# Two stages of a graph network's second layer made one: edge messages kept in an on-chip ring, node sums and LayerNorm beside them

## Chip, cores and metric

The kernel runs on one core of a Trainium2 chip. The metric is the device time of one execution in microseconds (us). The engines are PE (matrix), DVE (vector), ACT (scalar), POOL (GpSimd) and SP (which here only issues DMAs). Memory on the chip is SBUF, and PSUM for PE's results.

## The reference

50,000 nodes with 128 values each, 25,000 edges with source and destination, sorted by destination. Two layers, each followed by a residual sum and a LayerNorm:

```python
# layer 0: messages, sums at the nodes, MLP with two BatchNorms
msg = relu(h[src] + edge_attr)
z = (1 + eps) * h + segment_sum(msg, dst, n)
z = relu(batchnorm(relu(batchnorm(z @ W1, g1, b1)) @ W2, g2, b2))
x = layernorm(x + z + h)
# layer 1: an MLP of the edge length makes weights of four paths
emb = exp(-0.5 * ((clip(r, 0, 1) - k / 7) * 7) ** 2) * 8 ** 0.5 * (r <= 1)   # k = 0..7
w = silu(silu(emb @ mlp_w0 + b0) @ mlp_w1 + b1) @ mlp_w2 + b2                # (E, 4, 32)
ss, vv = (s @ W_up0 / 32 ** 0.5)[src], (v @ W_up1 / 32 ** 0.5)[src]          # 32 and 32 x 3 values
m0, m1 = w0 * ss, w1 * ss * Y1
m2, m3 = w2 * vv, w3 * (vv . Y1) / 3 ** 0.5                                  # Y1 = 3 ** 0.5 * edge_vec / |edge_vec|
out = segment_sum([m0, m3 | m1, m2], dst, n) @ [W_out0 | W_out1] / 64 ** 0.5 / 16
x = layernorm(x + out)
```

All of it is float32.

## The kernel before

Nodes and edges lie in tiles of R = 125 rows; a chunk is TC = 4 tiles. There are NC = 100 node chunks and EC = 50 edge chunks. Each engine has a program of its own, written out in order; semaphores tie them together. A stage ends with all engines meeting, and most stages hold their own SBUF and PSUM tiles.

The stages: **set-up** (0 to 23 us) turns the edge lists and makes `loc`, the place of each edge within a node tile, and `slots`, the tile of edges at which a node tile begins. **Layer 0 sums** (29 to about 400 us): POOL gathers source rows (`gather_rows`, one indirect DMA for a tile), DVE adds the attributes and makes one-hot matrices by comparing `node_iota` with `loc` (L855), ACT writes the messages to a ring of RING = 40 tiles (L957), and PE multiplies one-hots with two neighbouring tiles of the ring (L923, 8 products a chunk). DVE also prepares the edge directions and embeddings `emb` here. **Layer 0's matrix stage** (to about 705 us), **its BatchNorm, residual and LayerNorm** (to 967 us), which writes `x_after_layer0` to memory.

**Edge stage of layer 1** (`for a in range(EC + 5)`, from 968 us). POOL gathers x1 rows (L1458). DVE copies a piece of `emb`, PE turns it (L1478), ACT copies it back (L1541). PE makes the two hidden layers (L1483, L1490), ACT applies Silu (L1545, L1549) and rounds (L1553), DVE takes the rest (L1585). PE turns the gathered rows (L1497), makes the path weights from rounded and rest parts (L1504), the up product (L1511), DVE multiplies both (`products`, L1594), PE multiplies by the output matrices (`outputs`, L1519), and DVE combines with the edge directions (`combine`, L1606 to L1618) into `mo`. SP stores `mo` to the tensor `msg` in memory. The output matrices are applied to the edges' messages, ahead of the sums.

**Skipped slow path.** If the edges do not fit the ring's assumptions, `slow_i` is 1 and another way is taken. For these inputs it is 0, and each engine branches over it. `slow_path(1)` stands between the two last stages. `either(eng, program)` reads `slow_i` and takes one of two programs.

**Node stage of layer 1** (from about 1306 us). SP loads messages from `msg` into the ring and x1 rows in quads of four chunks. Of the G = 8 one-hot groups of a chunk, DVE makes 5 (L1732) and POOL makes POOL_HOT = 3 (L1692). PE aggregates (L1713) into one of four PSUM banks, DVE adds x1 (L1746), and `Norm` does the LayerNorm: `moments` (L1245) for each chunk, and for each quad `halves`, `square`, `variance`, ACT's `root` (Sqrt, L1279), `invert` (L1286), `offset`; ACT scales (L1303, four instructions a chunk) and issues the stores (L1317). DVE runs `norm.dve_run` with the one-hot of chunk c, the sum of chunk c - 2 and the norm's steps behind it; ACT scales eight chunks behind.

Of the kernel before, what the change touches and what calls it, by code (L numbers as in the profile page):

```python
# [19 lines left out]
I32 = mybir.dt.int32  # L20
# [91 lines left out]
def gnn_kernel(nc, x, src, dst, edge_attr_128, edge_attr_3, edge_weight, eps, W1, g1, b1, W2, g2, b2,  # L112
# [32 lines left out]
    with root:  # L145
# [37 lines left out]
        emb = sb("emb", [R, ET, NB])  # L183
# [27 lines left out]
        k_i = sb("k_i", [R, NB], I32)  # L211
        k_f = sb("k_f", [R, NB])
        ew = sb("ew", [R, ET])
        xc = sb("xc", [R, ET])
        mask = sb("mask", [R, ET])
# [14 lines left out]
        with ExitStack() as ctx:  # L230
# [5 lines left out]
            next_e, ew_e = sb("next_e", [ROWS, 2, R]), sb("ew_e", [ROWS, 2, R])  # L236
# [15 lines left out]
            p_ids, p_ew, p_eps, p_row0 = pb("p_ids"), pb("p_ew"), pb("p_eps"), pb("p_row0")  # L252
# [3 lines left out]
            s_ew, s_vec, s_load = sem("edge_weights_loaded"), sem("edge_vectors_loaded"), sem("inputs_loaded")  # L256
# [6 lines left out]
            s_ew_t, s_vec_t = sem("edge_weights_transposed"), sem("edge_vectors_transposed")  # L263
# [5 lines left out]
            with nc.Block() as block:  # L269
# [13 lines left out]
                def _(pool):  # L283
# [8 lines left out]
                    pool.iota(k_i[:, :], [[1, NB]], base=0, channel_multiplier=0).then_inc(s_iota, 1)  # L292
# [18 lines left out]
                def _(pe):  # L311
# [27 lines left out]
                    pe.wait_ge(s_ew, 16)  # L339
                    for h in range(2):  # L340
                        mm = pe.transpose(p_ew[0:R, h * ROWS:(h + 1) * ROWS], ew_e[:, h, :], ident[0:ROWS, 0:ROWS])
                    mm.then_inc(s_ew_t, 1)
# [8 lines left out]
                def _(act):  # L351
# [4 lines left out]
                    load(ew_e[:, :, :], edge_rows(edge_weight), s_ew)  # L356
# [3 lines left out]
                def _(dve):  # L360
# [27 lines left out]
                    dve.tensor_copy(k_f[:, :], k_i[:, :])  # L388
# [26 lines left out]
                    dve.wait_ge(s_ew_t, 1)  # L415
                    dve.tensor_copy(ew[:, :], p_ew[0:R, 0:ET])
# [241 lines left out]
        with layer0:  # L658
# [17 lines left out]
            s_embx, s_embe = sem("exponent_ready"), sem("exp_done")  # L676
# [15 lines left out]
            with nc.Block() as block:  # L692
# [92 lines left out]
                def _(dve):  # L785
# [18 lines left out]
                    def embedding_arguments():  # L804
                        ch.step(dve.tensor_scalar(xc[:, :], ew[:, :], 0.0, 1.0, ALU.max, ALU.min))
                        ch.step(dve.tensor_scalar(xc[:, :], xc[:, :], float(NB - 1), None, ALU.mult))
                        ch.step(dve.tensor_scalar(mask[:, :], ew[:, :], 1.0, float(NB) ** 0.5, ALU.is_le, ALU.mult))

                    def embedding_exponents():
                        ch.step(dve.tensor_tensor(emb[:, :, :], xc[:, :].unsqueeze(2).to_broadcast([R, ET, NB]),  # L810
                                                  k_f[:, :].unsqueeze(1).to_broadcast([R, ET, NB]), ALU.subtract))
                        dve.tensor_tensor(emb[:, :, :], emb[:, :, :], emb[:, :, :], ALU.mult).then_inc(s_embx, 1)

                    def directions():
# [4 lines left out]
                                          ALU.mult)  # L819

                    def embeddings():
                        dve.wait_ge(s_embe, 1)
                        dve.tensor_tensor(emb[:, :, :], emb[:, :, :], mask[:, :].unsqueeze(2).to_broadcast([R, ET, NB]),
                                          ALU.mult)

                    def weights():
# [10 lines left out]
                        dve.tensor_scalar(w_up[:, :], w_up[:, :], float(MUL) ** -0.5, None, ALU.mult)  # L837
                        c_out = float(2 * MUL) ** -0.5 / 16.0
# [35 lines left out]
                    def program(slow):  # L874
                        ch.n = 0
                        blank_weights()
                        if slow:
                            direction_norms()
                            embedding_arguments()
                            embedding_exponents()  # L880
                            directions()
                            embeddings()
# [904 lines left out]
```

## Time and profile before

| what | value |
|---|---|
| median of 3 runs | 1578.02 us (1575.37 to 1588.29) |
| profiled execution | 1582.16 us, its span 1580.5 us |
| instructions in the span | 27761 |
| PE, DVE busy | 1207.6 us (76%), 1129.0 us (71%) |
| POOL, ACT busy | 1022.5 us (65%), 817.7 us (52%) |
| mean granted TensorE clock | 0.896 of full speed |
| edge stage and node stage of layer 1 with the end | 968.4 to 1580.5 us |

The span runs from the first to the last instruction of one execution; the run's own time lies a little above it. The shares of busy time are means over stages with different limits, so they bound nothing by themselves. Line numbers are those of the kernel before. "Idle before" is the time in which the engine did nothing ahead of an instruction, with what ended it; "issue" means that nothing the profile shows was waited for. A matmul's end is modelled: one instruction may overlap the next, so occupancy is read from start to start.

### The profile page before, as it was taken

The page shows a single profiled execution, that of the slowest core. Times are in us where ns is not written, and L with a number is a line of the kernel's source. Part 1 is how long each engine was busy: PE and PEld are TensorE (multiplying, and loading weights), DVE is VectorE, ACT ScalarE, POOL GpSimd, SP SyncE. Part 2 cuts the span into 40 slices and gives each one's busy share as a digit, 9 for nine tenths or more (in the row PEclk, how much of TensorE's full clock was granted, in tenths as well). Part 3 has the DMA queues.
Part 4 walks back from the last instruction along what each step waited for, and adds up shares of the span by engine and source line. Part 5 has one row for each costly group of instructions (what it writes and reads, how often), then busy time and mean ns, then how long its engine had stood idle before and what let it go on. Part 6 is the DMA issues. An engine that isn't in the chain of part 4 may idle for free. (4 is left out here: it accounts for less than half of the span.)

```text
span 1580.5 us, 27761 instructions
## 1 busy us (share of the span) xinstructions
PE 1207.6 (76%) x7718; PEld 1040.7 (66%) x7718; DVE 1129.0 (71%) x2557; ACT 817.7 (52%) x1690; POOL 1022.5 (65%) x943
## 2 busy tenths in 40 slices
PE   3789999989799999963443333999888866888882
PEld 1789989889577777753433332776666646777772
DVE  4557856655599999986777660666556655999993
ACT  0122322222578888863877773454444420676666
POOL 5888888882345555533333334888888847999991
PEclk9999999999799999996655555999999997999997
DMA  3999999993334444329999972233333329999994
GB/s 76 155 203 245 204 202 213 206 210 104 124 123 135 140 140 137 119 73 249 331 305 307 298 230 76 68 94 82 81 82 81 81 77 186 237 275 274 274 263 130
DMA packets 273460, 272.25 MB, mean 172 GB/s; under 512 B 38103, under 2 KB 254840, under 8 KB 267090
## 3 DMA queue, kind: packets, MB, share of 16 engines
q1 hardware_dynamic: 175185, 173.79, 46.7%
q0 software_dynamic: 36000, 51.67, 11.8%
q10 hardware_dynamic: 62155, 45.31, 9.2%
q8 instruction: 62, 1.02, 0.3%
q14 instruction: 58, 0.48, 0.1%
HBM read 167.85 MB, written 102.40 MB: 171 GB/s over the span
## 5 line engine op out<-in xcount | busy, mean ns | idle before, releaser
L1303 ACT ACTIVATE norm_o<-norm_u,norm_nb,norm_var 125x128 f32<-125x128 f32 x800 | 317.0, 479 | 39.3 <-issue 37.8
L225 POOL DMA_INDIRECT xg<-in_x_dram,src_all x200 | 288.9, 1444 | 71.6 <-issue 71.6
L1458 POOL DMA_INDIRECT x1g<-x_after_layer,src_all x200 | 256.3, 1282 | 71.5 <-issue 70.9
L1692 POOL TENSOR_SCALAR hot<-node_iota,loc 125x125 f32<-125x125 f32 x300 | 230.6, 788 | 28.5 <-POOLq L168 20.3
L1713 PE MATMUL p_agg<-message_ring,hot 125*125 x1600 | 203.8, 282 | 50.5 <-issue 32.2
L1713 PEld LDWEIGHTS p_agg<-message_ring,hot 125*125 125x125 f32 x1600 | 186.2, 191 | 68.1 <-issue 68.1
L923 PE MATMUL p_agg<-message_ring,hot 125*125 x1600 | 195.8, 277 | 16.5 <-DVE hot L855 16.5
L1397 PE MATMUL p_r<-ident,r 128*125 128x128 f32 x400 | 94.4, 430 | 143.9 <-POOL r L1371 130.4
L923 PEld LDWEIGHTS p_agg<-message_ring,hot 125*125 125x125 f32 x1600 | 187.3, 192 | 16.8 <-issue 16.8
L1397 PEld LDWEIGHTS p_r<-ident,r 128*125 128x125 f32 x400 | 87.3, 306 | 151.1 <-issue 99.6
L1094 POOL TENSOR_TENSOR zt_rest<-zt_in,zt_rounded 128x500 fp32r<-128x500 f32 x75 | 120.4, 1606 | 85.8 <-ACT zt_rounded L1135 85.8
L1245 DVE BATCH_NORM_STATS2 norm_st<-norm_u 125x6 f32<-125x128 f32 x800 | 172.0, 277 | 3.6
L1141 ACT ACTIVATE hid<-p_h,shift,scale 128x500 f32<-128x500 f32 x200 | 142.8, 765 | 36.6 <-PE p_h L1108 36.6
L1180 DVE TENSOR_TENSOR hid_rest<-hid,hid_rounded 128x1000 fp32r<-128x1000 f32 x100 | 161.3, 1613 | 0.1
L1371 POOL TENSOR_SCALAR r<-yt,scale,shift 128x500 f32<-128x500 f32 x75 | 56.8, 758 | 156.0 <-DMA yt<-z_transposed 146.3
L1594 DVE TENSOR_TENSOR m<-p_up,wq 128x500 f32<-128x500 f32 x100 | 63.2, 673 | 121.7 <-PE p_up L1511 118.2
L957 ACT ACTIVATE message_ring<-xg 125x512 f32<-125x512 f32 x50 | 31.5, 630 | 228.4 <-DVE xg L849 228.4
L931 PE MATMUL p_gram<-z 125*128 125x129 f32 x800 | 109.5, 280 | 30.6 <-DVE z L868 30.6
L931 PEld LDWEIGHTS p_gram<-z 125*128 125x128 f32 x800 | 98.3, 194 | 35.0 <-DVE z L868 35.0
L855 DVE TENSOR_TENSOR hot<-node_iota,loc 125x1000 f32<-125x1000 f32 x100 | 119.2, 1193 | 0.0
L1409 DVE SCALAR_TENSOR_TENSOR norm_u<-p_r,x2s 125x512 f32<-125x512 f32 x100 | 68.4, 684 | 70.0 <-PE p_r L1397 56.9
L849 DVE TENSOR_TENSOR xg<-xg,attr 125x512 f32<-125x512 f32 x50 | 34.4, 689 | 97.6 <-DMA xg<-in_x_dram,src_all 95.5
(210 smaller groups left out, 2518.7 us busy)
## 6 DMA issues: line engine op xcount, KB each, us to landing
xs<-in_x_dram SPq DMA_DIRECT2D x25, 896.0 KB
x2s<-in_x_dram SPq DMA_DIRECT2D x25, 896.0 KB
x_after_layer<-norm_o POOLq DMA_DIRECT2D x25, 896.0 KB, 9.9
x3s<-x_after_layer SPq DMA_DIRECT2D x25, 896.0 KB
out_dram<-norm_o ACTq DMA_DIRECT2D x25, 896.0 KB
z_transposed<-zt SPq DMA_DIRECT2D x75, 250.0 KB, 8.1
zt_in<-z_transposed SPq DMA_DIRECT2D x75, 250.0 KB, 2.7
z_transposed<-y ACTq DMA_DIRECT2D x75, 250.0 KB, 2.3
```

What stands on the lines that cost most here:

```text
L225: pool.indirect_dma_start(out=xg[k % ES][:, j, :], out_offset=None, in_=x, in_offset=bass.IndirectOffsetOnAxis(ap=src_all[:, k * TC + j:k ...
L923: mm = pe.matmul(p_agg[c % 2][0:R, j * D:(j + 1) * D], hot[c % 3][:, 2 * j + k, :], ring[:, k:k + RING, :][:, bass.ds(at[j], 1), :] .rearr ...
L931: pe.matmul(p_gram[:, 0:D + 1], z[c % 4][:, j, 0:D], z[c % 4][:, j, 0:D + 1], start=False, stop=False, skip_group_check=True)
L1094: pool.tensor_tensor(z_lo[b % 4][:, :], z_in(n, b), z_hi[b % 4][:, :], ALU.subtract)\
L1141: ins = act.activation(hid[b % 4][:, h, :], p_h[b % 2][h][:, 0:CN], ACT.Relu, bias=shift1[:, h:h + 1], scale=scale1[:, h:h + 1])
L1180: dve.tensor_tensor(hid_lo[b % 4][:, :, :], hid[b % 4][:, :, :], hid_hi[b % 4][:, :, :], ALU.subtract).then_inc(h_lo_ready, 1)
L1245: ins = dve.bn_stats(self.st[b // QD][:, b % QD * TC + j, :], self.u[b][:, j, :])
L1303: ins = act.activation(self.o[h][:, b % QD, j, :], self.u[b][:, j, :], ACT.Identity, bias=self.nb[h][:, g:g + 1], scale=self.var[h][:, g:g ...
L1397: mm = pe.transpose(p_r[b % 4][0:R, j * D:(j + 1) * D], r[b // QD][:, :, b % QD * TC + j], ident[:, :])
L1458: pool.indirect_dma_start(out=xg[k % ES][:, j, :], out_offset=None, in_=x1_dram, in_offset=bass.IndirectOffsetOnAxis(ap=src_all[:, k * TC ...
L1692: ins = pool.tensor_scalar(hot[c % 4][:, g, :], node_iota[0:R, :], loc[:, t, k:k + 1], None, ALU.is_equal)
L1713: mm = pe.matmul(p_agg[c % 4][0:R, j * D:(j + 1) * D], hot[c % 4][:, 2 * j + k, :], ring[:, k:k + RING, :][:, bass.ds(at[j], 1), :] .rearr ...
```

## The change

The edge stage and the node stage of layer 1 become one stage of STEPS = EC + 13 = 63 steps. In step a, with k = a - 4:

- POOL gathers edge chunk a and makes the last one-hot group (of eight) for node chunks 2a - 13 and 2a - 12. DVE makes the other seven. Three one-hot buffers stand where four stood.
- PE: turn(k), outputs(k - 1), hidden layer, path weights and up product of k, aggregation of chunks 2a - 15 and 2a - 14.
- ACT: copy of the turned rows, Silu, scale of 2a - 26, path weights, scale of 2a - 25 and store, root of a quad.
- DVE: norm steps and sum of 2a - 17, one-hot, combine(k - 1), norm steps and sum of 2a - 16, products(k), one-hot, rest of the hidden layer.
- `combine` writes into the ring in SBUF; the first tile is copied behind the last (`mirror`, every tenth chunk). SP only loads x1 quads. `msg` is written in the slow case alone.
- PSUM holds two aggregation banks where four stood; hidden layers and turned rows share one bank, `p_xt`.

The embedding is held transposed (`emb_t`, 64 rows by 25 x 125) from set-up on: eight loads put the edge lengths there, layer 0's sums stage makes the embedding in five parts (DVE and ACT in odd and even steps from 37 and 40), and the factor of 8 ** 0.5 goes into `w_mlp0`. The turn of the embedding in the edge stage goes. Directions move from step 37 to 33, weights from 45 to 35. `slow_path(1)` now follows the joined stage, and a separate stage that only the slow case enters follows that.

```diff
-                    load(ew_e[:, :, :], edge_rows(edge_weight), s_ew)
+                    for n in range(NB):
+                        load(emb_t[n::NB, :, :], edge_weight.rearrange("(i j p) -> j i p", j=G, p=R), s_ew)
...
+                    def embedding_exponents(g):
+                        part = emb_t[:, g * EMB_STEP:(g + 1) * EMB_STEP, :]
+                        ch.step(dve.tensor_scalar(far[:, :, :], part, 1.0, 1e4, ALU.is_gt, ALU.mult))
+                        ch.step(dve.tensor_scalar(part, part, 0.0, 1.0, ALU.max, ALU.min))
+                        ch.step(dve.tensor_scalar(part, part, float(NB - 1), center[:, 0:1], ALU.mult, ALU.subtract))
+                        ch.step(dve.tensor_tensor(part, part, far[:, :, :], ALU.add))
+                        dve.tensor_tensor(part, part, part, ALU.mult).then_inc(s_embx, 1)
...
+            HOTS, EDGE_HOT = 3, 1
+            STEPS = EC + 13
+            def chunk_at(a, lag):
+                return [c for c in (2 * a - lag, 2 * a - lag + 1) if 0 <= c < NC]
...
+                    def one_hot(c):
+                        wait_reuse(pool, a_done, c - HOTS + 1)
+                        for g in range(G - EDGE_HOT, G):
+                            t, k = c * TC + g // 2, g % 2
+                            ins = pool.tensor_scalar(hot[c % HOTS][:, g, :], node_iota[0:R, :],
+                                                     loc[:, t, k:k + 1], None, ALU.is_equal)
+                        ins.then_inc(p_ready, 1)
+                        for a in range(STEPS):
+                            if 0 <= a < EC:
+                                gather(a)
+                            if not slow:
+                                for c in chunk_at(a, 13):
+                                    one_hot(c)
...
+                    def turn(k):
+                        pe.wait_ge(g_done[k % ES], (k // ES + 1) * (16 * TC))
+                        wait_reuse(pe, t_copied, k)
+                        done = min(k + 4, EC)
+                        pe.wait_ge(r_h1, (done + 1) // 2)
+                        pe.wait_ge(r_h2, done // 2)
...
+                    def aggregate(c):
+                        chunks = min(c // 2 + 2 + c % 2, EC)
+                        pe.wait_ge(o_ready, c + 1)
+                        pe.wait_ge(p_ready, c + 1)
+                        pe.wait_ge(c3, chunks)
+                        pe.wait_ge(mirrored, (chunks - 1) // RC + 1)
+                        wait_reuse(pe, norm.u_ready, c - 1)
...
+                            if 0 <= k < EC:
+                                turn(k)
+                            if 0 <= k - 1 < EC:
+                                outputs(k - 1)
+                            if a < EC:
+                                (hidden1 if a % 2 else hidden0)(a // 2, k)
+                            if 0 <= k < EC:
+                                path_weights(k)
+                                up(k)
+                            if not slow:
+                                for c in chunk_at(a, 15):
+                                    aggregate(c)
...
+                            scaled = [] if slow else chunk_at(a, 26)
+                            if 0 <= k < EC:
+                                turned(k)
+                            if a < EC:
+                                (hidden2 if a % 2 else hidden1)(a // 2)
+                            for c in scaled[:1]:
+                                norm.scale(act, c // S, c % S)
+                            if 0 <= k < EC:
+                                path_weights(k)
+                            for c in scaled[1:]:
+                                norm.scale(act, c // S, c % S)
+                                norm.store(act, c // S, c % S)
+                            if not slow:
+                                for c in chunk_at(a, 20)[1:]:
+                                    norm.root(act, c // S, c % S)
...
-                        out_m = mo[i % EP][:, c * TC:(c + 1) * TC, :]
+                        at = k % RC * TC
+                        out_m = ring[:, at:at + TC, :]
...
+                    def nodes(c):
+                        for f, lag in ((norm.offset, 5), (norm.invert, 4)):
+                            if 0 <= c - lag < NC:
+                                f(dve, (c - lag) // S, (c - lag) % S)
+                        if 0 <= c < NC:
+                            total(c)
+                        for f, lag in ((norm.halves, 1), (norm.moments, 0), (norm.square, 1), (norm.variance, 2)):
+                            if 0 <= c - lag < NC:
+                                f(dve, (c - lag) // S, (c - lag) % S)
...
+                            if not slow:
+                                nodes(2 * a - 17)
+                                for c in chunk_at(a, 13)[:1]:
+                                    one_hot(c)
+                            if 0 <= k - 1 < EC:
+                                combine(k - 1, slow)
+                                if not slow and (k - 1) % RC == 0:
+                                    mirror(k - 1)
+                            if not slow:
+                                nodes(2 * a - 16)
+                            if 0 <= k < EC:
+                                products(k)
+                            if not slow:
+                                for c in chunk_at(a, 13)[1:]:
+                                    one_hot(c)
+                            if a % 2 and a < EC:
+                                rest_of_hidden(a // 2)
```

## Rows read from the trace of the kernel before

**Rows 1.** Busy time by stage: window, length, busy (instructions) of each engine, clock, DMA.

```profile
600.00:694.00 94.00, 94.00 (x408) 73.91 (x408) 94.00 (x103) 81.37 (x134) 53.43 (x33) 1.00 0.37 116
...
1000.00:1284.00 284.00, 255.33 (x1524) 197.82 (x1523) 175.32 (x364) 128.73 (x225) 229.42 (x180) 1.00 0.31 84
...
1306.00:1550.00 244.00, 202.04 (x1586) 184.59 (x1587) 227.87 (x775) 142.22 (x372) 230.56 (x300) 0.97 1.05 249
1550.00:1580.50 30.50, 1.78 (x16) 1.58 (x15) 5.48 (x26) 20.64 (x54) 0.00 (x0) 0.61 0.50 135
```

**Rows 2.** Costliest groups on the page (busy us, mean ns of one | idle before, releaser).

```profile
L225 POOL DMA_INDIRECT xg<-in_x_dram,src_all x200 | 288.9, 1444 | 71.6 <-issue 71.6
L1458 POOL DMA_INDIRECT x1g<-x_after_layer,src_all x200 | 256.3, 1282 | 71.5 <-issue 70.9
L1692 POOL TENSOR_SCALAR hot<-node_iota,loc 125x125 f32<-125x125 f32 x300 | 230.6, 788 | 28.5 <-POOLq L168 20.3
...
L855 DVE TENSOR_TENSOR hot<-node_iota,loc 125x1000 f32<-125x1000 f32 x100 | 119.2, 1193 | 0.0
...
L1732 DVE TENSOR_TENSOR hot<-node_iota,loc 125x625 f32<-125x625 f32 x100 | 80.0, 802 | 9.5 <-issue 9.5
```

**Rows 3.** Waits of POOL in 960 to 1306 us: total, times, longest.

```profile
POOL x1g L1458 <- issue: 70.9, 198, 10.9
```

**Rows 4.** Timeline of DVE in the node stage: start, length, what.

```profile
1450.48 0.80 DVE L1732 TENSOR_TENSOR hot<-node_iota,loc 125x625 f32<-125x625 f32 x1
...
1459.84 0.80 DVE L1732 TENSOR_TENSOR hot<-node_iota,loc 125x625 f32<-125x625 f32 x1
```

**Rows 5.** Timeline at the edges of the last two stages.

```profile
968.40 0.30 DVE L1622 MEMSET emb_in<- 125x128 f32 x2 [20.10 <-PEq L168]
...
998.75 0.28 DVE L1618 TENSOR_TENSOR mo<-p_o,gr 125x128 f32<-125x128 f32 x1
...
1322.16 0.69 DVE L1746 TENSOR_TENSOR norm_u<-x3s,p_agg 125x512 f32<-125x512 f32 x1 [10.51 <-DMA x3s<-x_after_layer]
...
1553.06 0.69 DVE L1746 TENSOR_TENSOR norm_u<-x3s,p_agg 125x512 f32<-125x512 f32 x1 [0.34 <-ACT norm_o L1303]
...
1573.70 2.06 ACTq L1317 DMA_DIRECT2D out_dram<-norm_o  x2
```

**Rows 6.** Timeline of DVE in an edge chunk.

```profile
1102.54 1.26 DVE L1594 TENSOR_TENSOR m<-p_up,wq 128x500 f32<-128x500 f32 x2 [2.63 <-PE p_up L1511]
...
1105.97 0.67 DVE L1585 TENSOR_TENSOR h_rest<-h,h_rounded 128x500 fp32r<-128x500 f32 x1
```

**Rows 7.** Timeline of PE in an edge chunk.

```profile
1099.56 0.48 PE L1504 MATMUL p_w<-h_rounded,w_mlp_rounded 128*128 128x500 f32 x1
...
1101.01 1.00 PE L1511 MATMUL p_up<-xt,w_up 128*128 128x500 f32 x2
1101.84 1.04 PE L1519 MATMUL p_o<-w_outA,m 128*125 128x128 f32 x8
...
1103.59 0.27 PE L1478 MATMUL p_m<-ident,emb_in 125*128 125x125 f32 x1
...
1105.47 0.65 PE L1497 MATMUL p_xt<-ident,x1g 125*128 125x125 f32 x4
```

**Rows 8.** Timeline of PE in layer 0, aggregation and what follows it.

```profile
199.99 1.91 PE L923 MATMUL p_agg<-message_ring,hot 125*125 x16
201.74 1.06 PE L931 MATMUL p_gram<-z 125*128 125x129 f32 x8
```

**Rows 9.** Timeline of ACT: a table load, and work after a store's issue.

```profile
143.85 1.28 ACT L974 ACT_TABLE_LOAD   x1
145.14 0.37 ACT L974 ACTIVATE nrm<-nrm 125x200 f32<-125x200 f32 x1
...
1453.30 3.19 ACT L1303 ACTIVATE norm_o<-norm_u,norm_nb,norm_var 125x128 f32<-125x128 f32 x8 [1.71 <-issue]
```

**Rows 10.** Timeline of DVE, first instruction of layer 0.

```profile
29.03 0.17 DVE L786 MEMSET zero<- 125x132 f32 x1 [6.25 <-PEq L168]
```

More of the change, by code:

```diff
@@ L338, in _ @@
                     pe.matmul(p_eps[:, 0:1], ones[0:1, :], eps_in[:, :], start=True, stop=True).then_inc(s_epsmm, 1)
[L339 to L342, printed above, removed]
+                    pe.wait_ge(s_center, 1)
+                    pe.matmul(p_eps[0:G * NB, 1:2], center_f[:, :], ones[0:1, 0:1], start=True, stop=True)\
+                        .then_inc(s_center_t, 1)
                     pe.wait_ge(s_vec, 16)
@@ L1454, in _, with gather @@
                 def _(pool):
-                    for k in range(EC):
+                    def gather(k):
                         wait_reuse(pool, t_done, k - ES + 1)
@@ new lines, in program @@
+                    def program(slow):
+                        pe.wait_ge(wl_ready, 1)
+                        for a in range(STEPS):
+                            k = a - 4
+                            if 0 <= k < EC:
[10 more added lines that the diff above has]
+                                    aggregate(c)
@@ L1628, in _, with mirror @@
-                    for i in range(2):
-                        embedding(i)
-                    for a in range(EC + 5):
-                        if 0 <= a - 4 < EC:
-                            products(a - 4)
-                        if 0 <= a - 5 < EC:
-                            combine(a - 5)
-                        if a % 2 and a < EC:
-                            rest_of_hidden(a // 2)
-                        if a % 2 and a + 3 < EC:
-                            embedding(a // 2 + 2)
+                    def mirror(k):
+                        dve.wait_ge(c3, k + 1)
+                        dve.tensor_copy(ring[:, RING, :], ring[:, 0, :]).then_inc(mirrored, 1)
@@ L1640, in gnn_kernel @@
+                    either(dve, program)
         slow_path(1)
@@ L1673, in program @@
-                    def program(slow):
-                        for a in range(NC + 8):
-                            if not slow and a % QD == 0 and a // QD < EPAIRS:
-                                messages(a // QD)
-                            if 0 <= a - 8 < NC:
-                                load_quad(sp, xs, x1_tiles, x_load, norm.u_ready, (a - 8) // S, (a - 8) % S)
-                                if slow:
-                                    load_quad(sp, ax, agg_tiles, s_load, norm.u_ready, (a - 8) // S, (a - 8) % S)
@@ L1698, in _ @@
-                @block.tensor
-                def _(pe):
-                    def aggregate(c):
-                        _, at = nc.values_load_multi_w_load_instructions(
-                            slots[0:1, c * TC:(c + 1) * TC], engines=(mybir.EngineType.PE,), min_val=0,
-                            max_val=RING - 1,
-                            skip_runtime_bounds_check_because="a place in the ring, made on the chip from compares")
-                        pe.wait_ge(o_ready, c + 1)
-                        pe.wait_ge(d_ready, c + 1)
-                        i = (min(c // 2 + 2 + c % 2, EC) - 1) // 2
-                        pe.wait_ge(m_load[i % RP], loads_before(i))
-                        wait_reuse(pe, norm.u_ready, c - 3)
-                        for j in range(TC):
-                            for k in range(2):
-                                mm = pe.matmul(p_agg[c % 4][0:R, j * D:(j + 1) * D], hot[c % 4][:, 2 * j + k, :],
-                                               ring[:, k:k + RING, :][:, bass.ds(at[j], 1), :]
-                                               .rearrange("p a d -> p (a d)"), start=(k == 0), stop=(k == 1))
-                        mm.then_inc(a_done, 1)
-                    def program(slow):
-                        if not slow:
-                            for c in range(NC):
-                                aggregate(c)
-                    either(pe, program)
```

305 lines of the change are left out of this document (139 added, 166 removed).

## The prediction

> **What bounds the kernel now.** I read the busy time by stage first. The change touches the last two stages: the edge stage of layer 1 (from 968.4 us to about 1303) and the stage that adds the messages to the nodes and normalises (1306 to 1580.5). The reader is to see two stages with different limits [rows 1]. In 1000 to 1284 PE is busy 255 of 284 us, POOL, DVE and ACT 229, 175 and 129; in 1306 to 1550 DVE is busy 228 of 244 us and PE 202. What paces the edge stage is POOL although PE looks fuller: 200 gathers of 1.282 us [rows 2], each with 0.30 us of issue in front ((70.9 - 10.9) / 197) [rows 3], so 4 x 1.58 = 6.3 us for a chunk of 4 tiles; 45 of these are the 284 us. The node stage is paced by DVE: four node chunks take from 1450.48 to 1459.84 = 9.36 us, 2.34 a chunk [rows 4]. Between the stages lies a cold start: the node stage begins at about 1306, and its first sum starts at 1322.16, after 10.5 us of waiting for its rows [rows 5]. Both stages with the end take 1580.5 - 968.4 = 612.1 us.
>
> **The change, part by part.** The two stages become one, in which a full step makes one edge chunk and handles two node chunks; there are 50 and 100 of them. In place of the sum of two limits stands the largest engine's work of both, so I add up each engine's work for a step.
>
> DVE. From the first product at 1102.54 to the start of the rounding rest at 1105.97 are 3.43 us (two products, the five operations of combine); the rest, 0.67 us, falls to every second chunk, 0.34 [rows 6]. The copy of the embedding goes. That is 3.77. A node chunk was 2.34, but DVE now makes 7 of 8 one-hot groups and not 5: a column costs (1193 - 802) / 375 = 1.04 ns [rows 2], so 250 more are 0.26; 2.60 a chunk, 5.20 a step. Sum 8.97 us. The five mirror copies are nothing beside that.
>
> PE. Start to start, since its ends are modelled: path weights 1099.56 to 1101.01 = 1.45, up 0.83, outputs 1101.84 to 1103.59 = 1.75 [rows 7]. The four transposes are 0.65 with their end, which overlaps what follows as that of the outputs does; 0.45. The two small MLP products I estimate from the same forms: eight short instructions every second chunk as half an output group (0.44), two long ones as half of up (0.42). That is 5.34; the transpose of the embedding goes. An aggregation takes 199.99 to 201.74 = 1.75 us where PE never waits [rows 8], two are 3.50. Sum 8.84 us.
>
> POOL. Four gathers, 6.3, and two one-hot groups of 0.788 [rows 2], 1.58. Beside DVE's one-hots in the first layer the mean gather is 1.444 us and not 1.282 [rows 2]: 0.65 a step more. Sum 8.5 us. POOL's order is new: gather(a), then the groups for chunks 2a-13 and 2a-12, and the second waits for the aggregation of chunk 2a-15. Behind that wait the next four gathers are queued. PE's transposes want those only four steps later, over 30 us, so the wait costs nothing; without that cover it would cost POOL's distance to PE, up to 0.5 us a step.
>
> ACT. Its 128.7 us in 45 steps are 2.86, less some 0.13 for the embedding's copy, 2.73; its node part is (142.2 + 20.6) / 100 = 1.63 a chunk, 3.26 a step [rows 1]. New are table loads: Silu and Sqrt now alternate, with one Sqrt in two steps, so two loads in two steps. A load takes 1.28 us from 143.85, and the Sqrt behind it starts at 145.14: 1.3 a step [rows 9]. The stores' issue held ACT for 1.71 us once in four node chunks [rows 9], 0.85 a step. Sum 8.15 us. Its order can cost about 0.8 a step more, where it waits for PE's hidden product with node work queued behind; the load ahead of Silu falls into that wait.
>
> The Trainium skill, "ScalarE: Activation LUTs" (What ACT_TABLE_LOAD costs), gives each switch a load of about 1283 ns and a DRAIN of about 1380 ns, and asks to batch calls by table set, which speaks against this change. By its figures ACT would stand at an estimated 9.5 us a step and the sum below would be some 28 to 32 us higher. The trace agrees on the load and shows no such gap behind it.
>
> So DVE 8.97, PE 8.84, POOL 8.5, ACT 8.2: nearly level, and the largest is the floor. The friction's lower bound is nothing: in 600 to 694, in layer 0's matrix stage, DVE and PE are both busy 94.0 of 94.0 us, so two level engines can feed each other without loss [rows 1]. The upper bound comes from the order: a quad's square root stands at the end of ACT's step, and DVE's reciprocal at the very start of its next; DVE's products want ACT's path weights, which stand behind a scale; PE's outputs want those products. Added up from the durations above, each of these has between 0 and about 1 us to spare, so a late ACT costs up to 1 us a step. I take 0.2, near to the level engines' row: 9.2 us, and keep 8.97 and 10.
>
> The 50 loads and 50 stores of the message tensor go. In full flow no engine waited for them, so they are worth nothing beyond the cold start that is counted below.
>
> The joined stage then. The first combine ends at 999.03 [rows 5], three more at 6.3 make 1018, plus 2 for the branch now ahead of the first gather and 2 for the first aggregations: 1022, which is 53.6 us. Then 46 full steps of 9.2 = 423. Seven node chunks remain, 7 x 2.60 = 18. From the last sum to the last store's issue it was 1553.06 to 1573.70, 20.6 us with 13 chunks to scale; now about 10 x 1.63 = 16. The end stays 1580.5 - 1573.7 = 6.8 [rows 5]. The skipped slow path stood between the stages; now it stands at the end with a second skipped block. Two such blocks and a boundary held DVE for 6.25 us between set-up and layer 0 [rows 10]; I take 5. The sum is 522.4 against 612.1: 89.7 us less.
>
> Layer 0 and set-up. The embedding is now made transposed: 25 DVE operations of 625 columns instead of six of 200 and 1600, about 8 us more DVE work, and five exponentials for one. The stage is paced by its gathers ((1.444 + 0.36) x 4 = 7.2 us an edge chunk [rows 2]), and DVE has room beside them; if that cover fails it costs 8. In the set-up eight small loads now stand ahead of the edge vectors on ACT's queue; those are wanted some 15 us later. Their wait and the earlier weights are hidden too. Together -1 to +8, taken as 0.
>
> **The number.** The profiled execution took 1582.2 us (span 1580.5), 4 more than the median of 1578.0. 1582.2 - 89.7 = 1492.5, and against the median 1488.3. I say 1489 us, 5.6% less.
>
> **Rivals.**
> (1) The engines lose to each other: ACT's step ends late, DVE's reciprocal waits for it, PE's outputs follow. For it: four sums within 10% and a chain with little slack. Against: the 94.0 of 94.0 [rows 1]. Steps of 9.8 to 10.5; at 10.2 it is 46 us more, 1535, at 10.5 1549.
> (2) Each table switch holds ACT for a second span as long as the load: ACT 8.15 + 1.28 = 9.4, with half of its waits 9.8 a step, 28 us more: 1517. Against: the Sqrt that starts right behind its load [rows 9]. This is the cited page's rule.
> (3) Slower than before: POOL becomes the bound, as its gathers are stretched by a DVE that is busy nearly all the time. At a mean gather of 2.4 us a step is 4 x (2.4 + 0.3) + 1.6 = 12.4, 147 us more: 1636. The gain is gone at a step of 11.15 us, a mean gather of 2.1. Against: 0.16 us of stretch in the first layer [rows 2]. The Trainium skill's "GPSIMD Engine Reference" (Key points) says that GpSimd contends for its SBUF interfaces with DVE instructions that have two SBUF inputs, as the one-hots are; the stretch agrees.
> (4) The floor is lower, since summed rows hold small overlaps: 8.8 a step and an end cheaper by 5 us: 1466.
> (5) It does not overlap as it says: the node work trails, and the two parts stand one after the other. Then only the cold start goes, about 20 us, and DVE's larger share costs 100 x 0.26 = 26: 1584. The order written out speaks against it.
>
> **How the numbers follow.** Forecast, steps of 8.97 to 9.7: 0.61; (1) 0.18; (2) 0.06; (3) 0.06; (4) 0.06; (5) 0.03. The range goes from (4) to the upper end of (1), 1466 to 1548. A measurement of this kernel tells about 1% from no change. Faster by over 1% are the forecast, (1), (2) and (4): 0.91; within 1% is (5), 0.03; slower is (3), 0.06.
>
> **What would show it.** In the middle of the joined stage the first products of successive edge chunks stand 9.2 us apart; DVE and PE are both busy above 95%; the mean gather is 1.4 to 1.5 us; ACT has some 50 table loads of 1.28 us with nothing behind them; the clock is granted in full. What DVE waits there is small and names ACT's square root or path weights. The joined stage with the end is some 520 us, and layer 0 as long as before. I am wrong if DVE idles over 1 us a step, if the mean gather is above 2 us, or if the clock falls.

## The result and the profile after

The changed kernel takes 1490.67 us (median of 4 runs, 1486.49 to 1494.93) against 1583.15 us for the kernel before on the same chip (4 runs). The ratio of the times is 0.9418, with a 95% interval of 0.9356 to 0.948: 5.8% faster. It ran again among the experiments (6 runs): 1488.92 us, ratio 0.9416 (0.936 to 0.9472). The forecast was 1489 us. The profiled execution took 1493.94 us, its span 1492.3 us. Of a kernel among the experiments, e_three_less, two of six runs took 1484 us, over 1.5% more than its fastest; its ratio goes by the other four.

First the busy time by stage of the kernel after, in the columns of [rows 1]. The stretches are: the start of the joined stage up to the end of the fourth `combine`, the 46 steps behind it, most of layer 0, and a stretch out of the middle of the 46 steps.

```profile
968.00:1031.25 63.25, 40.18 (x186) 30.03 (x187) 21.89 (x40) 17.78 (x27) 46.04 (x36) 0.74 0.46 84
1031.25:1445.98 414.73, 410.00 (x2970) 361.59 (x2968) 406.48 (x1075) 301.79 (x596) 297.55 (x262) 1.00 0.59 134
...
50.00:400.00 350.00, 317.39 (x2779) 312.13 (x2779) 235.99 (x293) 86.63 (x158) 265.12 (x181) 0.99 0.82 190
1060.00:1400.00 340.00, 339.50 (x2456) 299.44 (x2456) 333.34 (x887) 261.91 (x513) 260.09 (x229) 1.00 0.63 142
```

Two stages with one bound each [rows 1] have become one in which PE is busy 339.5 and DVE 333.3 of 340 us. The 46 steps take 414.7 us, 9.02 us each. To take this stretch out of a trace, look for its boundary instructions. Here these are the last operation of `combine` (L1693) for the 4th and the 50th edge chunk and the last store's issue (the last sum, L1714, starts at 1461.57); they answer to [rows 5].

```profile
1030.97 0.28 DVE L1693 TENSOR_TENSOR message_ring<-p_o,gr 125x128 f32<-125x128 f32 x1
...
1445.73 0.28 DVE L1693 TENSOR_TENSOR message_ring<-p_o,gr 125x128 f32<-125x128 f32 x1
...
1479.33 1.43 ACTq L1313 DMA_DIRECT2D out_dram<-norm_o  x2
```

The groups of POOL and of DVE's one-hots on the page, in the columns of [rows 2]:

```profile
L1465 POOL DMA_INDIRECT x1g<-x_after_layer,src_all x200 | 278.3, 1391 | 73.5 <-issue 73.2
L1476 POOL TENSOR_SCALAR hot<-node_iota,loc 125x125 f32<-125x125 f32 x100 | 68.1, 682 | 75.4 <-PE p_agg L1576 73.2
L1704 DVE TENSOR_TENSOR hot<-node_iota,loc 125x875 f32<-125x875 f32 x100 | 106.1, 1061 | 3.4 <-PE p_agg L1576 3.4
```

The layer 1 gathers were stretched from 1282 to 1391 ns, DVE's wider one-hot takes 1061 ns (the forecast's 802 + 260 is 1062), and POOL waits for aggregations for 73.2 us in all, time that it has to spare, as it needs 8.1 us of a step. Last, two steps of the joined stage on ACT (start, length, what, idle before):

```profile
1200.87 0.68 ACT L1609 ACTIVATE h<-p_xt,b_mlp 128x500 f32<-128x500 f32 x1 [1.74 <-PE p_xt L1523]
...
1206.42 1.28 ACT L1275 ACT_TABLE_LOAD   x1
1207.72 0.22 ACT L1275 ACTIVATE norm_var<-norm_var 125x16 f32<-125x16 f32 x1
1207.84 0.57 ACT L1618 ACTIVATE xt<-p_xt 128x500 f32<-128x500 f32 x1
1208.43 1.28 ACT L1604 ACT_TABLE_LOAD   x1
```

The square root starts 0.02 us behind its table load; 40 such loads stand in the joined stage, 1283 ns each.

### The profile page after: what moved, and what is told of

It reads as the page before. It is cut to its first block and busy times, and to the rows that moved or that the text cites. A ratio compares the mean times of both kernels' runs of the same rounds, so it can differ in the third digit from the quotient of the medians.

```text
span 1492.3 us, 27536 instructions
## 1 busy us (share of the span) xinstructions
PE 1179.1 (79%) x7693; PEld 1037.1 (69%) x7693; DVE 1162.8 (78%) x2555; ACT 857.3 (57%) x1707; POOL 885.1 (59%) x743
## 3 DMA queue, kind: packets, MB, share of 16 engines
q10 hardware_dynamic: 63609, 46.01, 10.1%
## 5 line engine op out<-in xcount | busy, mean ns | idle before, releaser
L1299 ACT ACTIVATE norm_o<-norm_u,norm_nb,norm_var 125x128 f32<-125x128 f32 x800 | 321.0, 481 | 12.7 <-DVE norm_nb L1289 9.4
L1465 POOL DMA_INDIRECT x1g<-x_after_layer,src_all x200 | 278.3, 1391 | 73.5 <-issue 73.2
L916 PE MATMUL p_agg<-message_ring,hot 125*125 x1600 | 197.0, 278 | 15.7 <-DVE hot L853 15.7
L1576 PE MATMUL p_agg<-message_ring,hot 125*125 x1600 | 189.2, 276 | 10.3 <-DVE norm_u L1714 6.3
L1241 DVE BATCH_NORM_STATS2 norm_st<-norm_u 125x6 f32<-125x128 f32 x800 | 173.0, 279 | 4.4
L1476 POOL TENSOR_SCALAR hot<-node_iota,loc 125x125 f32<-125x125 f32 x100 | 68.1, 682 | 75.4 <-PE p_agg L1576 73.2
L1704 DVE TENSOR_TENSOR hot<-node_iota,loc 125x875 f32<-125x875 f32 x100 | 106.1, 1061 | 3.4 <-PE p_agg L1576 3.4
```

The source lines that it names most:

```text
L916: mm = pe.matmul(p_agg[c % 2][0:R, j * D:(j + 1) * D], hot[c % 3][:, 2 * j + k, :], ring[:, k:k + RING, :][:, bass.ds(at[j], 1), :] .rearr ...
L1241: ins = dve.bn_stats(self.st[b // QD][:, b % QD * TC + j, :], self.u[b][:, j, :])
L1299: ins = act.activation(self.o[h][:, b % QD, j, :], self.u[b][:, j, :], ACT.Identity, bias=self.nb[h][:, g:g + 1], scale=self.var[h][:, g:g ...
L1465: pool.indirect_dma_start(out=xg[k % ES][:, j, :], out_offset=None, in_=x1_dram, in_offset=bass.IndirectOffsetOnAxis(ap=src_all[:, k * TC ...
L1576: mm = pe.matmul(p_agg[c % 2][0:R, j * D:(j + 1) * D], hot[c % HOTS][:, 2 * j + k, :], ring[:, k:k + RING, :][:, bass.ds(at[j], 1), :] .re ...
L1704: dve.tensor_tensor(hot[c % HOTS][:, 0:G - EDGE_HOT, :], node_iota[0:R, :].unsqueeze(1).to_broadcast(shape), loc[:, c * TC:(c + 1) * TC, : ...
```

## The experiments

All ran in 5 rounds beside the kernel before, in three groups (before: 1577.92, 1577.21 and 1580.04 us). The interval of a ratio is about half a per cent to either side, so a difference of less than 8 us between two experiments isn't told by their times. The step is told more sharply by the trace: the time from the 4th to the 50th `combine`, over 46, and the same from the 9th to the 41st, the middle 32. Two profiles of the same kernel gave 9.010 and 9.017 (middle: 9.043 and 9.066) and a third, with only the start changed, 9.009; so 0.05 us counts as no difference. Each difference is against the changed kernel.

| kernel | us, median | ratio (95%) | step, us | middle 32 |
|---|---|---|---|---|
| e_after, unchanged | 1488.92 | 0.9416 (0.936-0.9472) | 9.010 | 9.043 |
| e_embonly | 1577.89 | 0.9996 (0.9965-1.0027) | | |
| e_msgs | 1492.16 | 0.9454 (0.9404-0.9503) | 9.011 | 9.057 |
| e_late | 1489.1 | 0.9452 (0.9405-0.9498) | 9.009 | 9.057 |
| e_early | 1487.01 | 0.9416 (0.9367-0.9466) | 8.996 | 9.042 |
| e_dve8 | 1494.67 | 0.9458 (0.941-0.9507) | 9.152 | 9.199 |
| e_pool2 | 1496.02 | 0.949 (0.9445-0.9536) | 9.084 | 9.174 |
| e_nosqrt | 1485.85 | 0.9394 (0.9341-0.9447) | 8.963 | 8.987 |
| e_pe_less | 1484.08 | 0.9384 (0.9335-0.9432) | 8.990 | 9.053 |
| e_dve_less | 1480.68 | 0.9362 (0.9321-0.9403) | 8.907 | 8.978 |
| e_both_less | 1480.75 | 0.9377 (0.9332-0.9421) | 8.823 | 8.939 |
| e_three_less | 1470.9 | 0.9279 (0.922-0.9339) | 8.612 | 8.685 |

**e_after: the changed kernel again.**

> The changed kernel as it is, as the yardstick for the kernels that run beside it. Both theories: 1486 to 1495 us, 0.94 of the kernel before, and edge chunks 9.0 us apart in full flow, as in its first profile (50 last operations of combine from 1003.8 to 1445.7 us, the last 46 steps 9.02 us each).

It gave 9.010 us a step and the ratio of the first measurement.

**e_embonly: the kernel before with the transposed embedding alone** (all of the diff ahead of the joined stage, and the old edge stage with these lines for its own turn of the embedding):

```diff
-                        pe.wait_ge(r_tc, i + 1)
+                        wait_reuse(pe, r_h1, i)
...
-                                           emb_t[i % 2][:, :],
+                                           emb_t[:, i, :],
```

> The kernel before with the transposed embedding alone (set-up, layer 0 and the edge stage without the turn of the embedding; two stages as before, three POOL groups). The forecast put this part at nothing, -1 to +8 us. Theory overlap: within 5 us of the kernel before. Theory embedding: it carries 10 us or more of the gain.

The ratio is 0.9996. The gain is the joined stage's alone, and the embedding's extra DVE work in layer 0 is hidden. It is 12.8 us and not the forecast's 8: in 50 to 400 us DVE is busy 235.99 us in the kernel after (236.06 in e_embonly), where it was busy 223.15 before:

```profile
50.00:400.00 350.00, 316.81 (x2787) 312.18 (x2785) 223.15 (x273) 85.96 (x155) 262.13 (x181) 0.99 0.90 192
```

**e_msgs: the 50 message stores put back** into SP's queue between its loads, with the ring's reuse waiting for them; nothing reads what they store.

```diff
+                        work += [(2 * i + 6.5, 1, i) for i in range(EPAIRS)]
...
+                            wait_reuse(dve, m_store[k // 2 % RP], k // 2 // RP * 32)
```

> The 50 stores of messages to memory are put back into the joined stage (SP issues them from the ring, combine also waits for them); nothing reads them. The forecast priced the message traffic at nothing. Theory overlap (the gain is the joining itself): within 4 us of the changed kernel. Theory traffic (part of the gain is the 12.8 MB of stores that went): 10 us or more longer.

The same step to 0.002 us, with 169 GB/s in the middle where 142 were, and DVE busy 333.6 of the 340 us.

So the stores' traffic is worth nothing, as forecast. The 50 loads of the messages were not put back, so that they too were worth nothing is not shown. That the gain is the overlap follows from the step itself: an edge chunk took 6.3 us in one stage and its two node chunks 2 x 2.34 in the next, 11.0 us together, and now 9.02; over 46 steps these are 91 us.

**e_late and e_early: the start of the joined stage.** e_late makes SP hold its first x1 loads until a gathered chunk is turned. e_early does this too, and POOL gathers three chunks ahead of its branch.

```diff
+                        sp.wait_ge(t_done, 1)
...
+                    for a in range(3):
+                        gather(a)
                     either(pool, program)
```

> SP waits for the first turned edge chunk before it issues the loads of x1 quads. In the changed kernel six loads of 448 KB stand in the DMA queues when the first gathers are issued, and the fourth gather took 9.95 us to land instead of 3 to 5. Theory contention at the start: the first chunk is turned 5 to 6 us earlier and the whole is 4 to 6 us shorter, with steps of 9.0 as before. Theory none: the node work's first sum waits for its rows instead and the time is the same or up to 5 us longer.

> Nothing left out. GpSimd issues the gathers of the first three chunks of the joined stage ahead of its branch on the flag, and SyncE holds the stage's x1 loads until the first gathered chunk is turned. If the 4.6 us from the end of the stage before to the first gather are the branch and the code behind it, the first gather starts 2 to 4 us sooner, and the whole kernel ends 2 to 4 us sooner (0.15 to 0.3%: 1484 to 1487 us), at the edge of what can be measured. If they are the way from stage to stage itself, nothing changes.

In POOL's timeline the last store of the stage before and the first gather stand side by side; first before, then after, then e_early:

```profile
957.33 1.05 POOL L1312 DMA_DIRECT2D x_after_layer<-norm_o  x2 [5.10 <-ACT norm_o L1303]
969.25 1.75 POOL L1458 DMA_INDIRECT x1g<-x_after_layer,src_all  x1 [10.87 <-issue]
```

```profile
958.61 1.06 POOL L1308 DMA_DIRECT2D x_after_layer<-norm_o  x2 [5.09 <-ACT norm_o L1299]
975.55 1.34 POOL L1465 DMA_INDIRECT x1g<-x_after_layer,src_all  x1 [15.89 <-issue]
```

```profile
952.84 1.06 POOL L1308 DMA_DIRECT2D x_after_layer<-norm_o  x2 [5.09 <-ACT norm_o L1299]
964.76 1.34 POOL L1465 DMA_INDIRECT x1g<-x_after_layer,src_all  x1 [10.87 <-issue]
...
980.73 1.07 PE L1538 MATMUL p_xt<-ident,x1g 125*128 125x125 f32 x4 [0.86 <-ACT h L1613]
```

The way from stage to stage is 10.87 us of POOL's idle time; the branch ahead of the first gather makes it 15.89. So the branch, with the code behind it, costs 5.0 us and not the 2 of the forecast (4.4 to 5.0 in the eleven profiles that have it), and moving the gathers ahead of it gives all of it back. The last operation of the 50th `combine` then starts 478.0 us after that last store's issue, where it took 482.3 in e_after and 487.1 in the profile after. These two are the same kernel, and the part on the start below says what parts them; e_after is the one that e_early compares with. The timed difference, 1.9 us, lies within the noise, so the gain is shown in the trace alone.

In e_early and e_late the first chunk's turn waits for ACT's hidden layer (`<-ACT h`, the last row), not for its rows: the four steps of hidden layers that stand ahead of it run at a low clock (0.59 in 975 to 1002 of the kernel after). e_late's first turn came 11.4 us after its first gather and not the 14.5 of e_after, but nothing was gained: its fourth `combine` ended 71.5 us after that store's issue, against 68.1 in e_after and 72.6 in the profile after. Its first aggregation had to wait 4.82 us for POOL, as the part on the start shows.

**e_dve8 and e_pool2: the eighth one-hot group moved.** In e_dve8 DVE makes all eight, in e_pool2 POOL makes two.

```diff
-            HOTS, EDGE_HOT = 3, 1
+            HOTS, EDGE_HOT = 3, 0        (e_dve8, with POOL's one_hot and its wait left out)
+            HOTS, EDGE_HOT = 3, 2        (e_pool2)
```

> DVE makes all eight one-hot groups and POOL none: 125 columns more a chunk, 0.13 us, 0.26 a step on DVE, and 1.3 us a step less on POOL. Theory PE: DVE goes from about 8.75 to 9.0, so the step stays within 0.05 us and the time within 4 us. Theory DVE: the step rises by 0.26 to 9.27, 12 to 13 us more. If POOL's place in the ring of waits mattered, the time would fall.

> POOL makes two of the eight one-hot groups and DVE six: 0.26 us a step less on DVE, two more operations a step on POOL, 1.3 to 1.6 us. POOL stood at 6.6 + 4 x ... : gathers (1.39 + 0.30) x 4 = 6.8 and now four groups of 0.65 to 0.8 = 2.6 to 3.2, 9.4 to 10.0 us a step, over PE's 9.0. Theory PE with POOL next: POOL becomes the bound, step 9.4 to 10.0, 18 to 46 us longer. Theory DVE: the step falls to 8.8 or stays, and the time with it.

One group more on DVE (0.26 us a step) costs 0.14 to 0.16 us a step, so DVE bounds there. One fewer doesn't help, for POOL takes over, at 9.1 to 9.2 us and not the 9.4 to 10.0 that was expected. Its groups in 1060 to 1400 in e_pool2 are busy 206.7 and 91.2 us with 43.4 us ahead of them, 341 of 340 us:

```profile
L1465 POOL DMA_INDIRECT x1g<-x_after_layer,src_all x150 | 206.7, 1378 | 41.7 <-issue 41.7
L1476 POOL TENSOR_SCALAR hot<-node_iota,loc 125x125 f32<-125x125 f32 x148 | 91.2, 628 | 1.7
```

In the times, neither is told apart from the changed kernel; the traces alone put one group on POOL as the best of the three.

**e_nosqrt: ScalarE without table switches.** The last LayerNorm's square root becomes a copy.

```diff
-                    act.activation(self.var[h][:, :], self.var[h][:, :], ACT.Sqrt)
+                    act.activation(self.var[h][:, :], self.var[h][:, :], ACT.Copy)
```

> Leaves out the square root of the last LayerNorm (ACT copies the variance instead), so the two table loads in two steps go and only Silu's table is used. Theory PE: ACT's 1.3 us a step is spare, the step stays at 9.0; only the end gains 1 to 3 us. Theory ACT chain (the reciprocal at the head of DVE's step waits for a late ACT, rival 1 and 2 of the forecast): the step falls by 0.1 to 0.3 us, 5 to 14 us in all.

ACT's busy time falls from 265.5 to 218.0 of 340 us, 1.26 us a step, and the step by 0.05. The loads are hidden here.

**e_pe_less, e_dve_less, e_both_less, e_three_less: who sets the step.** After the result my theory was that PE sets it, for PE is busy 340 of 340 us in e_after and the chain of the middle is all PE. The rival was the forecast's floor, DVE. The first edit leaves out PE's third path-weight product (0.46 us a step), the second two of DVE's seven groups (0.52 us), the third both, the fourth also the square root.

```diff
-                            for n, (w, v) in enumerate(((wm_hi, h2_hi), (wm_hi, h2_lo), (wm_lo, h2_hi))):
+                            for n, (w, v) in enumerate(((wm_hi, h2_hi), (wm_hi, h2_lo))):
...
-                        shape = [R, G - EDGE_HOT, R]
+                        shape = [R, G - EDGE_HOT - 2, R]
```

> Leaves out the third product of the path weights (the weights' rest times the rounded hidden layer), so the path weights lack that part: 2 of 6 long instructions on PE in each step, 0.46 us. Theory PE (the joined stage is bound by PE at 9.0 us a step, DVE has 0.2 to 0.3 us to spare): the step falls to DVE's 8.75, by 0.25 us, in all 10 to 14 us less than the changed kernel. Theory DVE (the forecast's floor: DVE bounds at 8.97 and PE follows): the step stays at 9.0 and the time within 3 us. Theory friction (waits between engines make the step): anything between, with DVE idle growing by what PE gives back.

> Left out: two of the seven one-hot groups that VectorE makes of each node chunk of layer 1 (TensorE multiplies two of the other groups in their place), so VectorE loses about 2 x 0.26 = 0.52 us of its 8.9 us per step and no other engine gains work. The forecast's floor (VectorE's work sets the step): the step of 9.01 us falls by up to 0.5 us, to 8.5 us, or until TensorE's 8.85 to 9.0 us bound it. TensorE as the bound: no change, 9.0 us. Both nearly level, and a ring through both engines: a small gain, 8.85 to 8.95 us, 1480 to 1486 us in all.

> Left out: the two one-hot groups of VectorE (0.52 us per step) and the third path-weight product of TensorE (0.46 us per step) together. VectorE alone as the bound: the same step as with the two groups alone left out. Two level engines of which each holds the step when the other is relieved: neither alone gave much, and both together give 0.35 to 0.5 us per step, so 8.5 to 8.65 us and 1463 to 1470 us in all. A fixed rhythm of neither (the waits from engine to engine round the ring of a chunk): still 8.9 to 9.0 us.

> The same two left out, and the square root of the last LayerNorm's variances replaced by a copy, so that ScalarE loads no function tables there (about 1 us per step less work on it). ScalarE as third behind the two: with both relieved its 8.1 us and POOL's gathers are next, and without the table loads the step falls by another 0.1 to 0.3 us. Tables that hide in the waits of ScalarE: no more than the 0.05 us that the copy gave alone.

My theory fell: 0.46 us off PE gave 0.02 or less. The forecast's held. Of 0.52 us off DVE only 0.07 to 0.10 came back, because PE's floor lies that close behind. In e_dve_less PE hardly waits, and its turns of successive chunks stand 8.72 and 9.14 us apart, 8.93 on average:

```profile
1198.58 0.59 PE L1534 MATMUL p_xt<-ident,x1g 125*128 125x125 f32 x4
1207.30 0.59 PE L1534 MATMUL p_xt<-ident,x1g 125*128 125x125 f32 x4
...
1216.44 0.59 PE L1534 MATMUL p_xt<-ident,x1g 125*128 125x125 f32 x4
```

Both edits together gave 0.10 to 0.19, not the 0.35 to 0.5 that two level engines would give. Something third was nearly level with them. The waits of e_both_less in 1060 to 1400 name it (total, times, longest):

```profile
ACT h L1609 <- PE p_xt L1523: 34.0, 19, 2.1
ACT xt L1618 <- PE p_xt L1534: 31.1, 18, 3.5
...
DVE norm_var L1282 <- ACT norm_var L1275: 7.5, 19, 0.4
...
PE p_xt L1515 <- ACT xt L1618: 3.8, 14, 0.3
```

In e_pe_less PE had waited 6.3 us, in 20 pieces, for DVE's sums (L1714) alone. With both relieved, DVE waits for ACT's square root and PE for ACT's copy, though ACT itself waits 65 us for PE. That is a ring, and the chain of waits of e_both_less shows it whole, from one Silu of the second hidden layer to the next, two steps later:

```profile
1207.96 0.69 ACT h L1609
...
1213.51 1.28 ACT L1275
...
1214.81 0.22 ACT norm_var L1275
1215.02 0.48 ACT xt L1618
...
1215.64 1.12 PE p_xt L1515 x8
...
1225.70 0.69 ACT h L1609
```

ACT runs from its Silu through a scale, the path weights, a second scale, the table load and the root to the copy of the next turned rows, 7.54 us to the copy's end. PE's hidden product waits for that copy, and a full step of PE and one hidden product more lie ahead of the next Silu. The ring takes 17.74 us for two steps, 8.87 each (8.823 over the 46). In the kernel after, the same path is 1200.87 to 1208.41 on ACT and 10.1 us on PE, 8.9 a step. e_three_less takes the 1.28 us load out of it, and there the step falls by 0.21 to 0.25 us, where the same edit alone gave 0.05.

## Why the prediction was right, and where it was off

**The mechanism held.** A full step costs the largest engine's work of both stages, and the rest hides under it. e_msgs and e_embonly say that neither the stores saved nor the transposed embedding brings time.

**The floor.** The forecast was 8.97 for DVE and 8.84 for PE, from start to start. In 1060 to 1400 of the kernel after DVE is busy 333.34 of 340 us. Of the rest, these groups tell (columns of [rows 2]):

```profile
L1241 DVE BATCH_NORM_STATS2 norm_st<-norm_u 125x6 f32<-125x128 f32 x300 | 65.3, 280 | 1.9
L1665 DVE TENSOR_TENSOR m<-p_up,wq 128x500 f32<-128x500 f32 x76 | 47.6, 667 | 1.7 <-issue 1.7
L1684 DVE TENSOR_REDUCE gr<-gs 125x128 f32<-125x384 f32 x37 | 20.5, 553 | 1.3
...
L1282 DVE RECIPROCAL norm_var<-norm_var 125x16 f32<-125x16 f32 x19 | 4.8, 251 | 1.6 <-ACT norm_var L1275 0.4
```

The idle time ahead of the moments (L1241) and of the sum in `combine` (L1684) is the same 1.9 to 2.0 and 1.3 us in every experiment, also where DVE has room, so it belongs to DVE's own sequence. With it and 0.1 us ahead of the mirror copies DVE needs 336.7 of 340 us, 8.98 of a step of 9.066. What it waits for others is 1.7 us ahead of the products and 1.6 ahead of the reciprocal, 0.09 a step. PE needs 8.93 (e_dve_less). From the chain of waits of the kernel after in that stretch, which is PE alone:

```profile
1197.81 0.43 PE p_xt L1534 x4
...
1203.04 3.50 PE p_agg L1576 x32
1206.53 0.43 PE p_xt L1534 x4
...
1208.71 1.08 PE p_xt L1515 x8
...
1215.75 0.43 PE p_xt L1534 x4
```

The turns stand 8.72 and 9.22 us apart here, 8.97. So the size of the floor and its owner were right, the owner by 0.05 us only. PE has 0.1 us more than the forecast's 8.84, since the eight short hidden products take 1.08 us and not twice 0.44. The third is the ACT and PE ring of 8.9. The forecast listed the ring's parts (the root at the end of ACT's step, products behind path weights) as friction. It didn't add them up round, though all of their durations were there.

**Friction**, taken as 0.2 on 8.97, is 0.04 to 0.09 on 8.98: 9.02 against 9.2, so 414.7 against 423 us, 8.3 us better.

**The start** is the term that missed: "1022, which is 53.6 us". The fourth `combine` ended at 1031.25, 62.9 us after 968.40, 9.3 us more. Of these 1.3 are a stage before that ended later (958.61 for 957.33), which is no part of the change. The branch took 5.0 where 2 were taken. The first `combine` ended at 1004.08 (its last operation starts at 1003.80), 3.0 later than the 999.03 + 2 that the forecast held. The other 6.3 lie between the first and the fourth: 27.2 us, not 3 x 6.3 + 2. The second and the third chunk have 1.7 of these, for they don't go at POOL's pace but in one line from engine to engine. In the chain of waits of the kernel after, the second chunk's products go to PE's outputs, a hidden product and path weights, up, and back:

```profile
1005.38 1.27 DVE m L1665 x2
1006.70 2.01 PE p_o L1558 x16
...
1012.73 1.27 DVE m L1665 x2
```

That is 7.35 us. The fourth `combine` stands behind the first aggregation and took 12.9 us, 4.6 more than forecast. PE idled 3.97 us ahead of that aggregation, and POOL's timeline beside PE's says for what, first in the profile after, then in e_after, then in e_late:

```profile
1020.91 1.94 POOL L1476 TENSOR_SCALAR hot<-node_iota,loc 125x125 f32<-125x125 f32 x1
1023.05 2.77 PE L1576 MATMUL p_agg<-message_ring,hot 125*125 x16 [3.97 <-issue]
```

```profile
1017.07 0.63 POOL L1476 TENSOR_SCALAR hot<-node_iota,loc 125x125 f32<-125x125 f32 x1
1017.90 2.01 PE L1576 MATMUL p_agg<-message_ring,hot 125*125 x16 [1.18 <-issue]
```

```profile
1016.91 0.62 POOL L1476 TENSOR_SCALAR hot<-node_iota,loc 125x125 f32<-125x125 f32 x1
1017.73 3.77 PE L1577 MATMUL p_agg<-message_ring,hot 125*125 x16 [4.82 <-issue]
```

The aggregation starts 0.20 us behind the end of POOL's first one-hot group, which stands behind the gathers of seven chunks, 28 of them, 44 to 45 us after the first. In e_dve8, where POOL makes no group, PE doesn't idle there, and the fourth `combine` came 7.5 us after the third. A second cost follows the idle time. Where PE had idled 3.97 us or more, the granted clock fell (0.59 in 1026 to 1028 of the kernel after, 0.50 in 1017.7 to 1022 of e_late), and the fourth `combine` came 12.5 to 14.6 us after the third; where it had idled 1.2 us or less, the clock stayed at 1.00 and it came 8.0 to 8.4 us after. Both happen with the same kernel (12.9 in the profile after, 8.4 in e_after), so some 4.5 of the 9.3 us are not in every execution.

**The ends.** From the last `combine` to the last sum 15.6 us against 18; to the last store's issue 17.8 against 16, with 1.6 to 1.7 us of issue behind a store as in [rows 9]; from there to the end 13.0 against 11.8. All in all 62.9 + 414.7 + 15.6 + 17.8 + 13.0 = 523.9 us from 968.4, against a forecast of 522.4 (rounding 0.1). The close sum owes something to two misses that cancel, +9.3 and -8.3.

**POOL** needs (260.1 + 44.2) / 37.5 = 8.1 us, forecast 8.5: its one-hot took 682 ns and not 788. **ACT** needs 7.0 busy and 0.8 behind the stores, 7.8 against 8.15.

**The rivals.** (1) The engines lose 0.1 us a step or less to each other and not 0.8 or more. (2) Falls: nothing stands behind the 40 loads. The Trainium skill, "ScalarE: Activation LUTs" (What ACT_TABLE_LOAD costs), has a DRAIN of some 1380 ns behind each; no trace here shows one, and the time is that without it. The advice of that page of the Trainium skill (Table sets: the hidden batching unit) to batch calls by set holds in a narrower form: e_nosqrt shows the loads worth 0.05 us a step at most, and e_three_less 0.2 once PE and DVE have room. (3) Falls: the mean gather is 1.391 us. The stretch that the Trainium skill's "GPSIMD Engine Reference" (Key points) leads one to expect beside DVE's two-input instructions is there, 0.11 us, though no run shows that DVE is its cause. A bound by POOL was in reach: e_pool2 adds one group and POOL is full. (4) falls: the step is 9.02 and not 8.8, and the ends cost more, not less. (5) falls with the windows.

Of the signs that were named, the spacing (9.02 for 9.2), the busy shares, the bare loads, the full clock and an unchanged layer 0 came as said. The gather was at the lower edge, and the loads are 40, not some 50. DVE's waits ahead of the reciprocal come to 1.6 us of 340, of which the profile names the square root for 0.4.

**Open:** what the remaining 0.14 us a step above PE's 8.47 in e_three_less is, what the joined stage gains when POOL's first one-hot group alone is made sooner (no run tried it), and what the wait of POOL for the aggregations would cost with a shorter lead.

## What to carry to other kernels

When two stages are joined, add up each engine's work of one step from start-to-start times, and then add up the rings too: any path that leaves an engine in a step and comes back to it one or two steps later has a length, and that length over its steps is a floor like an engine's. Read an engine's need from start to start: its busy time alone left out 0.09 us a step here, enough to name the wrong engine. An engine busy 100% and holding the whole chain of waits need not be worth relieving; ask how far behind the next floors are (here 0.05 us), for only taking work from all of them gives time. Cost the start of a joined stage as the first chunk's way through all engines, and beside it each engine's queue up to the first piece that another waits for (here 28 gathers ahead of a one-hot group), and put the first gathers ahead of any branch.

## What the runs showed of the hardware

A branch on a value read at run time, ahead of POOL's first gather, with the code behind it, cost 5.0 us (10.87 to 15.89 us of idle time; 4.4 at least in the others), and gathers issued ahead of it didn't pay it. With DVE busy 94 to 99% of 1060 to 1400, a gather took 1.34 to 1.45 us on average in the twelve profiles, against 1.28 beside a DVE that was 62% busy. Within the twelve it doesn't follow DVE's share (1.34 at 97%, 1.45 at 98%), so that DVE is the cause is not shown. The clock was granted in full (1.00, which is 2.4 GHz) through all 340 us in the middle, and stood at 0.59 on average, mostly the lower level of 1.2 GHz, in the 27 us after 975, where PE was busy 17.8 us with gaps between short groups; there the eight short hidden products took 2.04 us and not 1.08. An idle stretch of PE of 4.82 us was followed by 0.50 (1.2 GHz) for the next 4.3 us in e_late, where 16 products of an aggregation took 3.77 us; in e_after 1.18 us of idle time were followed by 1.00 and 2.01 us.
